# Attention over a Sierpinski mask: score blocks j and j+64 side by side, with their own bank for part of the value products

## The edit

Blocks j and j+64 now lie side by side, in an order given by a fixed list that mixes the sizes. The queries of block j+64 are the first half of those of block j, so the pair is three equal parts of columns. The shift and the denominator sum each handle a pair in one operation (74 of them for 63 pairs, and two for the pair 0 and 64), on a shift vector and a sum of 3 x 512 columns. GpSimd sums all denominators; VectorE sums none. The maxima go to one target instead of two in turn, and both mask operations follow the last maximum. The products of blocks below 64 with bit 5 set go to a bank of their own (a half of `red`), where queries without bit 5 are 512 columns; VectorE adds it before the final sum. Banks of the layer norm and feed-forward steps, and a few of their places, change to make room.

```diff
+MIX = [32, 21, 53, 31, 63, 15, 23, 22, 26, 44, 56, 17, 39, 48, 51, ...
 def placement():
+    half = BLOCKS // 2
+    out, col = [(0, 0, block_cols(0)), (half, block_cols(0), block_cols(half))], 3 * HALF
+    for j in MIX:
+        n = block_cols(j)
+        while n > HALF - col % HALF or n // 2 > HALF - (col + n) % HALF:
+            col += HALF - col % HALF
+        out += [(j, col, n), (j + half, col + n, n // 2)]
+        col += n + n // 2
     return out, col
...
+def side_bank(j):
+    if j < BLOCKS // 2 and j >> 5 & 1:
+        return j & 31
+    return None
...
# TensorE, value products
+                pe.wait_ge(s_e0, it + 1)
                 for u in range(SUNITS):
                     pe.wait_ge(s_exp, it * SUNITS + u + 1)
                     for j, col, nj in ORDER[u]:
+                        apart = side_bank(j)
+                        if apart is not None:
+                            for off, n, rs in pieces(apart, nj, nbits=BITS - 1):
+                                for p in DIAGONAL:
+                                    last = mm(view_queries(side_sums[p, :], rs), vd[p, :, j],
+                                              view_block(score[p, col + off:col + off + n], rs),
+                                              start=(j == SIDE[0]), stop=(j == SIDE[-1]), skip_group_check=True)
+                            continue
                         for top in (0, 1):
...
# VectorE, maxima
-                    side = "q_t" if high > 0 and high % 2 else "red"
-                    r = view_queries(q_t[:] if side == "q_t" else red[:], rs)
+                    r = view_queries(red[:], rs)
...
-                V.tensor_tensor(red[:, 0:HALF], red[:, 0:HALF], q_t[:, 0:HALF], ALU.max).then_inc(s_max, 1)
+                mask_pairs(HALF, SEQ)
                 mask_pairs(0, HALF)
...
# VectorE, shift
-                for k, (u, col, off, n, rs) in enumerate(MAXP):
-                    last = V.tensor_tensor(s, view_queries(ring[:, 0, :], rs), s, ALU.add)
+                for k, (a, z) in enumerate(PAIR_UNITS):
...
+                        s = view_trio(score[:, col:col + 3 * row], row, off, n, rs)
+                        last = V.tensor_tensor(s, view_rows(shift3, rs), s, ALU.add)
...
-                for k, (u, col, off, n, rs) in enumerate(HIGHP):
...
-                        V.tensor_tensor(r, r, s, ALU.add).then_inc(s_dend, 1)
...
+                V.tensor_tensor(lacking, side_sums.rearrange("p (a r) -> p a r", r=32 * LO), lacking, ALU.add)\
+                    .then_inc(s_add, 1)
...
# GpSimd, denominators
-                for k, (u, col, off, n, rs) in enumerate(LOWP):
+                for k, (a, z) in enumerate(PAIR_UNITS):
...
+                        P.tensor_tensor(r, r, view_trio(score[:, col:col + 3 * row], row, off, n, rs), ALU.add)\
+                            .then_inc(s_den, 1)
+                pool.wait_ge(s_den, base + NDEN - 1)
+                P.tensor_tensor(q_t[:, 0:HALF], q_t[:, 0:HALF], den3[:, SEQ:SEQ + HALF], ALU.add).then_inc(s_den, 1)
```

More of the change, by code:

```diff
@@ L42, in block_cols @@
     return LO << (BITS - bin(j).count("1"))
[L45 to L70, removed]
-def placement():
[L76 to L81, removed]
+MIX = [32, 21, 53, 31, 63, 15, 23, 22, 26, 44, 56, 17, 39, 48, 51, 40, 52, 50, 3, 49, 38, 5, 13, 10, 60, 9, 58, 36, 35, 41,
+       6, 42, 25, 33, 19, 20, 54, 34, 46, 18, 28, 12, 61, 24, 7, 14, 11, 47, 2, 37, 62, 4, 55, 57, 27, 16, 29, 59, 30, 8,
+       45, 43, 1]
+def placement():
+    half = BLOCKS // 2
+    assert sorted(MIX) == list(range(1, half))
+    out, col = [(0, 0, block_cols(0)), (half, block_cols(0), block_cols(half))], 3 * HALF
[5 more added lines that the diff above has]
+        col += n + n // 2
     return out, col
@@ L87, with pieces @@
 SUNITS = (SCORE_COLS + UNIT - 1) // UNIT
-GAP = (sum(n for j, _, n in PLACE if j < BLOCKS // 2),
-       [c for j, c, _ in PLACE if j == BLOCKS // 2][0])
-def pieces(j, n, fixed_top=None, max_runs=2):
+def pieces(j, n, fixed_top=None, max_runs=2, nbits=BITS):
     held = {}
     if fixed_top is not None:
-        if j >> (BITS - 1) & 1:
+        if j >> (nbits - 1) & 1:
             if fixed_top:
                 return
-        held[BITS - 1] = fixed_top
+        held[nbits - 1] = fixed_top
     def runs(held):
         out = []
-        for k in range(BITS - 1, -1, -1):
+        for k in range(nbits - 1, -1, -1):
             kind = "fix" if (j >> k & 1 or k in held) else "free"
@@ L136, in split @@
             return
-        top = max(k for k in range(BITS) if not j >> k & 1 and k not in held)
+        top = max(k for k in range(nbits) if not j >> k & 1 and k not in held)
         yield from split({**held, top: 0})
@@ L141, in pieces, with trios, runs, split @@
     yield from split(held)
+def trios(j):
+    def runs(held):
+        out = []
+        for k in range(BITS - 2, -1, -1):
+            kind = "fix" if (j >> k & 1 or k in held) else "free"
+            val = held.get(k, 0)
+            if out and out[-1][0] == kind and kind == "free":
+                out[-1][1] += 1
+            elif out and out[-1][0] == kind:
+                out[-1] = [kind, out[-1][1] + 1, out[-1][2] * 2 + val]
+            else:
+                out.append([kind, 1, val])
+        return out
+    def split(held):
+        rs = runs(held)
+        strides = sum(r[0] == "free" for r in rs) - (rs[-1][0] == "free") + (rs[0][0] != "free")
+        if strides <= 2:
+            off = sum(LO << sum(1 for q in range(k) if not j >> q & 1) for k, v in held.items() if v)
+            yield off, LO << sum(r[1] for r in rs if r[0] == "free"), rs
+            return
+        top = max(k for k in range(BITS - 1) if not j >> k & 1 and k not in held)
+        yield from split({**held, top: 0})
+        yield from split({**held, top: 1})
+    yield from split({})
+def view_rows(ap, rs):
+    if rs[0][0] == "free":
+        wide = [["free", 0, 0]] + rs[1:]
+        names = [f"r{q}" for q in range(len(rs))]
+        sizes = {f"r{q}": (3 << r[1] if q == 0 else 1 << r[1]) for q, r in enumerate(rs)}
+        index = [slice(None) if r[0] == "free" else r[2] for r in wide]
+    else:
+        names = ["c"] + [f"r{q}" for q in range(len(rs))]
+        sizes = {"c": 3, **{f"r{q}": 1 << r[1] for q, r in enumerate(rs)}}
+        index = [slice(None)] + [slice(None) if r[0] == "free" else r[2] for r in rs]
+    v = ap.rearrange("p (" + " ".join(names) + " l) -> p " + " ".join(names) + " l", l=LO, **sizes)
+    return v[tuple([slice(None)] + index + [slice(None)])]
+def view_trio(ap, row, off, n, rs):
+    free = [(f"r{q}", 1 << r[1]) for q, r in enumerate(rs) if r[0] == "free"]
+    if rs[0][0] == "free":
+        free[0] = (free[0][0], 3 * free[0][1])
+        names = " ".join(k for k, _ in free)
+        return ap.rearrange(f"p ({names} l) -> p {names} l", l=LO, **dict(free))
+    part = ap.rearrange("p (c n) -> p c n", c=3)[:, :, off:off + n]
+    names = " ".join(k for k, _ in free)
+    return part.rearrange(f"p c ({names} l) -> p c {names} l", l=LO, **dict(free))
 def view_queries(ap, rs):
@@ L173 @@
 ORDER = [product_order(u) for u in range(SUNITS)]
-LAST_LOW = [j for blocks in ORDER for j, _, _ in blocks if j < BLOCKS // 2][-1]
-LAST_HIGH = ORDER[-1][-1][0]
-FIRST_HIGH = [j for blocks in ORDER for j, _, _ in blocks if j >= BLOCKS // 2][0]
+PV_ORDER = [j for blocks in ORDER for j, _, _ in blocks]
+def side_bank(j):
+    if j < BLOCKS // 2 and j >> 5 & 1:
+        return j & 31
+    return None
+SIDE = [j for j in PV_ORDER if side_bank(j) is not None]
+MAIN = [j for j in PV_ORDER if side_bank(j) is None]
+MAIN_LOW = [j for j in MAIN if j < BLOCKS // 2]
+assert SIDE[0] == 32 and MAIN[0] == 0
 def adaln_kernel(nc, x_t, pe_t, wa, wb, lnf, c_t, wmod, w_gate, we1, we3, we2,
@@ L198, in adaln_kernel @@
         keys, vt, ct, qry = (big[:, (8 + i) * SEQ:(9 + i) * SEQ] for i in range(4))
-        score = sb("score", [128, SCORE_COLS])
+        shift3 = ring.rearrange("p a n -> p (a n)")[:, 0:3 * HALF]
+        score = sb("score", [128, SUNITS * UNIT])
         h_in = sb("h_in", [128, SEQ])
-        q_t = sb("q_t", [128, SEQ])
+        den3 = sb("den3", [128, 3 * HALF])
+        q_t = den3[:, 0:SEQ]
         n_t = sb("n_t", [128, SEQ])
@@ L387, in adaln_kernel @@
         NMAX = len(MAXP)
[L388 to L401, removed]
+        MAX_STEPS = NMAX + 2
@@ new lines, in adaln_kernel @@
+        START_OF = {j: col for j, col, _ in PLACE}
+        PAIRS = [(START_OF[j], n // 2, off, k, rs) for j, _, n in PLACE if 0 < j < BLOCKS // 2 for off, k, rs in trios(j)]
+        FIRST_UNITS = [(0, 0), (1, 1)]
+        PAIR_UNITS = FIRST_UNITS + [(c // UNIT, max(col for j, col, _ in PLACE if col < c + 3 * r) // UNIT)
+                                    for c, r, _, _, _ in PAIRS]
+        NDEN = len(PAIR_UNITS) + 1
+        DEN_READ = [1 + max(k for k, (a, z) in enumerate(PAIR_UNITS) if a <= u <= z) for u in range(SUNITS)]
@@ L403, in adaln_kernel @@
```

(70 more changed lines are left out.)

111 lines of the change are left out of this document (48 added, 63 removed).

## The program it belongs to

```python
smask = (np.bitwise_and(i[:, None], i[None, :]) == 0)      # 1024 x 1024
scores = jnp.einsum('bhqd,bhkd->bhqk', q, k) * scale
scores = scores * smask          # masked scores are 0, not minus infinity
a = jax.nn.softmax(scores, axis=-1)
att = jnp.einsum('bhqk,bhkd->bhqd', a, v)
h = _ln(h + att @ wo + bo_, g1, be1)
ff = jax.nn.gelu(h @ w1 + b1_, approximate=False) @ w2 + b2_
h = _ln(h + ff, g2, be2)
```

## Baseline

| | |
|---|---|
| time, median of 3 | 3266.38 us |
| profiled execution, its own time | 3271.56 us |
| its span in the profile | 3269.8 us |
| mean granted clock of TensorE | 0.962 of full speed |
| TensorE matmuls busy | 2899.8 us (89%) |
| VectorE busy | 2453.0 us (75%) |
| ScalarE busy | 1884.5 us (58%) |
| GpSimd busy | 1464.7 us (45%) |
| VectorE, adds of denominators (L1110) | 275.8 us, 960 operations |
| chain that ended last: TensorE / VectorE / ScalarE | 55% / 26% / 10% |

### Its profile

The page is one execution under the profiler, slowest core; times in us unless marked ns, Lnnn a source line. Parts: engine busy times, 40 slices in busy tenths (PEclk is TensorE's granted clock), DMA queues, the critical chain, the costliest instruction groups (busy, mean ns, idle before and its releaser), DMA issues.

```text
span 3269.8 us, 155211 instructions
## 1 busy us (share of the span) xinstructions
PE 2899.8 (89%) x67324; PEld 1905.3 (58%) x67324; DVE 2453.0 (75%) x8607; ACT 1884.5 (58%) x2133; POOL 1464.7 (45%) x2621
## 2 busy tenths in 40 slices
PE   5789998989999998899999899899899989864998
PEld 3656666666665665666666566566666656622333
DVE  3878788778788787878878878787787887826444
ACT  5455665666675665566566566556666656543222
POOL 2545544643753654464374365446437436500000
PEclk8899999999999999999999999999999999976999
DMA  3001001101100100110110110011011011020000
GB/s 111 4 24 45 30 18 45 45 3 45 45 20 28 45 30 18 45 35 14 45 45 10 38 45 24 25 45 36 12 45 45 10 38 36 24 82 0 7 10 10
DMA packets 54544, 105.00 MB, mean 32 GB/s; under 512 B 6768, under 2 KB 34800, under 8 KB 53920
## 3 DMA queue, kind: packets, MB, share of 16 engines
q1 hardware_dynamic: 50464, 82.98, 7.4%
q10 hardware_dynamic: 3456, 12.58, 1.4%
HBM read 66.18 MB, written 29.36 MB: 29 GB/s over the span
## 4 chain that ended last, share of the span: by engine, by line
PE 55%; DVE 26%; ACT 10%; issue 8%; POOL 1%; DMA 1%; SPq 0%; DVEq 0%; POOLq 0%; ACTq 0%
PE acc L662 19%; PE ring L621 12%; DVE red L1042 10%; PE ring L573 5%; DVE red L1110 4%; ACT score L864 4%; PE red L567 3%; DVE score L1082 2%; PE ring L584 2%; PE acc L749 2%; PE ring L738 2%; PE ring L739 2%; PE acc L601 1%; ACT L767 1%; PE ring L513 1%
## 5 line engine op out<-in xcount | busy, mean ns | idle before, releaser
L1289 POOL TENSOR_TENSOR q_t<-q_t,score 128x32 f32<-128x32 f32 (+5 forms) x2304 | 998.8, 434 | 180.5
L621 PE MATMUL ring<-big 32*32 32x64 f32 (+5 forms) x26688 | 870.2, 283 | 105.8 <-ACT score L864 65.9
L662 PEld LDWEIGHTS acc<-score,big 32*32 32x32 f32 x37440 | 774.8, 135 | 303.1 <-issue 247.5
L662 PE MATMUL acc<-score,big 32*32 32x128 f32 (+6 forms) x37440 | 904.3, 248 | 43.0 <-issue 40.9
L1042 DVE TENSOR_TENSOR red<-red,score 128x32 f32<-128x32 f32 (+5 forms) x2520 | 759.5, 301 | 156.0 <-ACT score L864 84.6
L621 PEld LDWEIGHTS ring<-big 32*32 32x32 f32 x26688 | 631.0, 135 | 364.8 <-issue 313.0
L864 ACT ACTIVATE score<-ring 128x1024 f32<-128x1024 f32 (+3 forms) x456 | 420.0, 938 | 494.6 <-PE ring L621 494.3
L1082 DVE TENSOR_TENSOR score<-ring,score 128x64 f32<-128x64 f32 (+6 forms) x3312 | 662.5, 274 | 0.8
L884 ACT ACTIVATE score<-score 128x1024 f32<-128x1024 f32 (+3 forms) x456 | 430.3, 969 | 274.5 <-DVE score L1082 264.4
L1274 POOL TENSOR_TENSOR n_t<-big,n_t 128x1024 f32<-128x1024 f32 x24 | 56.9, 2371 | 943.1 <-ACT n_t L879 943.1
L1264 POOL TENSOR_TENSOR big<-big 128x512 f32<-128x512 f32 x240 | 301.8, 1258 | 267.5 <-DMA v_scratch<-big 250.6
(11 more groups left out here) (194 smaller groups left out, 2853.3 us busy)
## 6 DMA issues: line engine op xcount, KB each, us to landing
wb_s<-in_wb SPq DMA_DIRECT2D x24, 581.0 KB, 4.8
h_in<-h_scratch SPq DMA_DIRECT2D x24, 512.0 KB, 3.6
v_scratch<-big SPq DMA_DIRECT2D x24, 512.0 KB, 2.7
big<-v_scratch SPq DMA_DIRECT2D x384, 32.0 KB
res<-h_scratch SPq DMA_DIRECT2D x24, 512.0 KB, 3.6
h_scratch<-att ACTq DMA_DIRECT2D x24, 512.0 KB, 3.3
wa_s<-in_wa SPq DMA_DIRECT2D x24, 193.5 KB, 2.4
score<-in_x_t SPq DMA_DIRECT2D x8, 512.0 KB, 6.2
```

Of the source, the lines that this page charges most:

```text
L621: last = mm(view_block(dst[p, c:c + n], rs), kd[p, :, j], view_queries(qry[p, :], rs), start=True, stop=True)
L662: last = mm(view_queries(acc[p, :], rs), vd[p, :, j], view_block(score[p, col + off:col + off + n], rs), start=(j == 0), stop=(j == LAST_H ...
L1289: P.tensor_tensor(r, r, s, ALU.add).then_inc(s_den, 1)
```

## On the chip

New time over old: 1.0875, so slower.

The changed kernel took 3551.58 us (median of 4 executions, 3547.53 to 3553.89) beside 3266.04 us of the kernel before in the same session: 1.0875 times as long, 95% interval 1.0853 to 1.0896. That is 285.5 us, or 11.9 us in each of the 24 iterations.

What follows compares the result with a forecast made beforehand. The prediction took each of 24 iterations as a TensorE/VectorE score phase and a TensorE-bound weight phase. Gains of 1.2 and 1 us, 2.2 us per iteration, made 53 us: 3213 us, range 3130 to 3300.

Steps and rivals of the forecast that it cites:

- The value products gain 3.5 us per iteration.: Weight phase: merged pieces save 248 of 1560 matmul records per iteration; only small ones gain, taken as 3.5 us.
- GpSimd's adds make about 52 us and end at 1107, some 2 us late.: Weight phase: 77 GpSimd operations at about 0.15 us plus columns; TensorE arrives near 1105, losing about 2 of 3.5 us.
- A late end costs what it is late.: End of weight phase: GpSimd ending near 1107, TensorE arriving near 1105, priced as about 2 us lost.
- The single chain costs 4 us of VectorE time, against which mixed sizes and a shorter last unit give back 5.2 us; gain 1.2 us.: Score phase: lost overlap of maxima costs 4 us; mixed sizes spread TensorE's work, shorter last unit returns about 2 us.
- TensorE set the pace of the small blocks.: End of score phase: TensorE took 8.59 us for 245 recorded matmuls of small blocks and held up the others.
- The strongest way to the other side, 3314 us,: GpSimd runs 4 us longer and the single chain bounds the score phase: 2 us lost per iteration; slower overall: chance 0.22.

## Review

### Why the prediction was wrong

The forecast was 3213 us, faster by 53 us; the kernel became 285.5 us slower. The cause is what the change did beside its wide operations, at two places of each iteration. The score phase, in which the maxima are taken, grew from 47.1 to 54.6 us, and the stretch ahead of it by 4.0 us.

**Main cause, the score phase.** Two parts of the change lengthen it. The maxima now form one chain of dependent operations on VectorE; this alone, done to the kernel before, costs 189.0 us. And the first feed-forward product with its Gelus moved in between the last units. In the changed kernel with GpSimd's sums shortened (3416.7 us), giving back a second target for the maxima from the sixth unit on brought 75.8 us, and then moving the feed-forward step back behind the last unit brought 102.0 us, 177.8 us together. The shares depend on the order of undoing them. In one iteration of the changed kernel VectorE's chain ends 2.9 us after ScalarE's last copy, so the late copies can hide behind it; once the chain is short, they end the phase. Moving the step back while the chain stays long was not tried.

**Second cause, GpSimd.** It now sums all denominators and ends after TensorE has asked for them. With only its last 14 adds cut to 8 columns, the changed kernel took 3416.7 for 3551.6 us: 134.9 us.

With the three taken away, 312.7 us, the kernel took 3238.8 us, 24 us less than the kernel before (0.9921 times its time, interval 0.9902 to 0.994). This is a bound and no version to use, since part of the sums is left out.

Point by point:

- *The value products gain 3.5 us per iteration.* The count was right, 248 fewer records, and the size nearly: the stretch fell from 55.5 to 52.8 us on average over the iterations, the feed-forward steps in it included, 2.7 us. In all changed kernels it was 52.6 to 52.9 us. This step held.
- *GpSimd's adds make about 52 us and end at 1107, some 2 us late.* This step was mis-sized. The busy time was right, 47.5 + 1.9 + 1.0 + 1.3 = 51.7 us. But the adds depend on one another, and 0.078 us pass between two of them, 6 us in 77 operations, where the forecast left 2.6 us for waits. The row of the kernel before had it to be read: 96 adds stood in a stretch of 49.09 us while their busy time was 998.8 / 24 = 41.6 us. In the changed kernel the sums took 58.0 us. From a start near 1052.4 they would end at 1110.4, over 2 us after TensorE's old request at 1108.1, and over 5 us after one at 1105, where the forecast put the new one.
- *A late end costs what it is late.* It cost more. Shortening the sums let TensorE start the denominator product 3.1 us earlier and brought 5.6 us, since without the wait it came back at a mean granted clock of 0.96 for 0.66. In one iteration its first product took 3.12 us after the wait and 1.93 without it.
- *The single chain costs 4 us of VectorE time, against which mixed sizes and a shorter last unit give back 5.2 us; gain 1.2 us.* This is the step that failed most, in both terms. The chain alone costs 7.9 us per iteration in the kernel before. Taking the time by which two operations overlap, 0.06 to 0.08 us, for each of 65 operations gives the 4 us. The starts show the full price: 0.134 us apart with two targets and 0.267 in one chain at 64 columns, 0.13 us lost per operation. The 5.2 us did not appear: with the second target back from the sixth unit and the feed-forward step back, the mixed order still in place, the score phase takes 47.7 us for 47.1.
- *TensorE set the pace of the small blocks.* It had 8.59 us there in the chain of waits. But VectorE had so little room beside it that it set the pace as soon as its operations formed one chain: the phase grew by 6.3 us.
- *Moving the feed-forward step was put at nothing, without a reason.* With the chain short, it is worth 102.0 us, 4.3 us per iteration.
- *The strongest way to the other side, 3314 us,* named the right pair, GpSimd and the single chain, and set both too small: 2 us per iteration where 11.9 were measured.

Not settled: how much of the 102.0 us is TensorE's product and how much the table load and Gelus, which were moved together; where the remaining gain of the value products goes, as 2.7 us per iteration would be 65 us and the last kernel is 24 us faster (its first value product comes 1.1 us later than in the kernel before, its score phase is 0.6 us longer, with one more operation of 0.69 us, a mask, behind the last maximum); and whether a second target in PSUM would have been free of GpSimd's effect from the first unit on, as all banks of PSUM are in use and it was not tried.

### What to carry to other kernels

Price a run of dependent operations by the stretch that it takes in the timeline, or by the distance between starts, and never by the sum of durations: the gaps of 0.08 us on GpSimd and the 0.13 us lost per dependent operation on VectorE decided this case, together with a moved step that nobody had priced. Before giving an engine off the critical path more work, or merging two chains into one, work out when its result is asked for and how much room it has left there. A change that comes as a bundle has to be taken apart: here the side bank brought its 2.7 us per iteration in the weight phase, while a single target for the maxima, the length of GpSimd's sums and a moved feed-forward step cost 313 us around it.

### What the runs showed of the hardware

- Dependent maxima on VectorE cost twice the time of independent ones at 64 columns, 0.27 for 0.13 us from start to start. The difference is 0.12 to 0.13 us at 32, 64, 128 and 256 columns. The Trainium skill, page VectorE: DVE Perf Modes, section "The DRAIN you can't avoid", says that the next operation does not start until the pipe is empty, and qualifies it: one that is not held starts earlier. The trace shows the earlier start, 0.13 us after an operation that lasts 0.22, where the wait is for the operation before last and the two targets take turns.
- GpSimd, with all operands in SBUF, stops VectorE where both its inputs lie in SBUF too: a maximum of 64 columns took 1.27 us beside GpSimd's adds and 0.21 us without them (means 1.82 and 0.22 us over the trace). With one input in PSUM nothing was lost. GpSimd lost little: its adds of 512 columns took 1.29 us on average there and 1.26 in the kernel before.
- A wait of TensorE of 3.54 us was followed by a stretch with a mean granted clock of 0.69, and a product of 16 records took 3.12 us there. With a wait of 0.45 us the same product took 1.93 us, in a stretch at 1.00.
